# The experts' second biases as one bf16 product of 96 exact parts, placed behind the last expert pair

### What does this kernel compute?

```python
out = tokens
for e in range(E):                                  # E = 8, tokens 6250 x 256
    h = gelu(tokens @ w1[e] + b1[e], approximate=False)
    y = h @ w2[e] + b2[e]
    out = out + combine[:, e:e + 1] * y             # combine: two non-zero weights a row
```

### What was edited?

The two factors of the product are each split into three bf16 parts whose sum is the fp32 number. A new VectorE stage `cp` writes the three parts of the router weights, each three times, into 96 columns (24 used of each 32). The biases are loaded nine times into 96 rows and split once, before the attention's key-value blocks are finished. One bf16 product over the 96 rows then gives all nine products of parts. In `ORDER`, `cT` goes from before `f5` to behind `h3`, and `cb2` to behind `y1`. Apart from that the table of block ranges is cut from 128 to 64 columns.

```diff
-           ... h0 h1 h2 rt g2 mh f4 nx y0 cT
-           f5 g3 s0 h3 cb2 y1 s1 g4""".split()
+           ... h0 h1 h2 rt cp g2 mh f4 nx y0
+           f5 g3 s0 h3 cT y1 cb2 s1 g4""".split()
...
-        s_eb2 = sb("b_expert2", [EXP, D])
+        s_eb2 = sb("b_expert2", [CB, D])
+        s_b2p = sb("b_expert2_parts", [CB, D], BF16)
+        cparts = sb("combine_parts", [P, CB], BF16)
+        identb = sb("ident_b", [P, P], BF16)
...
-        ct = sb("combine_t", [EXP, P])
+        ct = sb("combine_t", [CB, P], BF16)
...
-            pool.dma_start(blk_rng[0], coli[:, 0]).then_inc(s_blk_w, 16)
+            pool.dma_start(blk_rng[0], coli[0:BLK, 0]).then_inc(s_blk_w, 16)
...
-                          (s_e1, ew1), (s_e2, ew2), (s_eb2, eb2)))
+                          (s_e1, ew1), (s_e2, ew2),
+                          *((s_eb2[32 * i + EXP * j:32 * i + EXP * (j + 1), :], eb2) for i in range(3) for j in range(3))))
...
-                    "cT": lambda: evac(ct[:, :], b_c[0:EXP, 256:256 + P], d_ct, d_ctT),
+                    "cT": lambda: evac(ct[:, :], ct_ps, d_ct, d_ctT),
...
                 def p_ct():
-                    pe.wait_ge(d_cb[0], at(d_cb, b))
+                    pe.wait_ge(d_cp[0], at(d_cp, b))
                     pe.wait_ge(d_eg[0], at(d_eg, b, 3))
-                    pe.transpose(b_c[0:EXP, 256:256 + P], rt[:, 1, :], identf[:, :]).then_inc(d_ct[0], 1)
+                    pe.transpose(ct_ps, cparts[:, :], identb[:, :]).then_inc(d_ct[0], 1)
                 def p_b2():
                     pe.wait_ge(d_ctT[0], at(d_ctT, b))
-                    pe.matmul(b_c[:, 0:D], ct[:, :], s_eb2[:, :], start=True, stop=True).then_inc(d_cb2[0], 1)
+                    pe.matmul(b_c[:, 0:D], ct[:, :], s_b2p[:, :], start=True, stop=True).then_inc(d_cb2[0], 1)
...
+            def split_b2():
+                dve.wait_ge(s_wload, 16 * 17)
+                _, _, link, close = chain_of(dve, b_chain, 0)
+                for i in range(3):
+                    r = slice(32 * i, 32 * i + 3 * EXP)
+                    for _ in range(i):
+                        link(v.tensor_copy(s_b2p[r, :], s_eb2[r, :]))
+                        link(v.tensor_tensor(s_eb2[r, :], s_eb2[r, :], s_b2p[r, :], ALU.subtract))
+                    link(v.tensor_copy(s_b2p[r, :], s_eb2[r, :]))
+                close()
+
             def kv_blocks():
+                split_b2()
...
+                def combine_parts():
+                    part = [cparts[:, 0:CB].rearrange("p (i r) -> p i r", i=3)[:, :, EXP * a:EXP * (a + 1)] for a in range(3)]
+                    over = lambda t: t.unsqueeze(1).broadcast_to([P, 3, EXP])
+                    dve.wait_ge(d_cb[0], at(d_cb, b))
+                    link(v.tensor_copy(part[0], over(rt[:, 1, :])))
+                    link(v.tensor_tensor(rt[:, 2, :], rt[:, 1, :], part[0][:, 0, :], ALU.subtract))
+                    link(v.tensor_copy(part[1], over(rt[:, 2, :])))
+                    link(v.tensor_tensor(rt[:, 2, :], rt[:, 2, :], part[1][:, 0, :], ALU.subtract))
+                    v.tensor_copy(part[2], over(rt[:, 2, :])).then_inc(d_cp[0], 1)
```

More of the change, by code:

```diff
@@ L28 @@
 GT = 6
+BLK = 64
 NG = CH // GT
@@ L42 @@
 EXP = 8
+CB = 96
 EPS = 1e-5
-D_CHAIN = 57
+D_CHAIN = 61
 M_CHAIN = 9
@@ L64 @@
 ORDER = """q br w0 y2 s2 qphi e0 w1 y3 s3 e1 att a0 e2 e3 k0 e4 f0 w2 k1 a1 attT a2 o w3 k2 w4 w5 f1 a3 a4 x1T k3
-           w6 k4 f1a f1b e5 f2a f2 ob f2b n2 n3 a5 a6 a7 k5 f3 a8 w7 w8 xmT g1 lg mg h0 h1 h2 rt g2 mh f4 nx y0 cT
-           f5 g3 s0 h3 cb2 y1 s1 g4""".split()
+           w6 k4 f1a f1b e5 f2a f2 ob f2b n2 n3 a5 a6 a7 k5 f3 a8 w7 w8 xmT g1 lg mg h0 h1 h2 rt cp g2 mh f4 nx y0
+           f5 g3 s0 h3 cT y1 cb2 s1 g4""".split()
 AHEAD = """br e0 e1 f0 e2 + e3 e4 + e5 f1 k0 f2 + + f3 + k1 f4 + + f5 + k2 + + + k3 + + + k4 + + + k5 + + + g1 + g2 + g3 + g4
@@ L135, in graph_block @@
         tile_rng = nc.dram_tensor("tile_range", (2, NT), F32).ap()
-        blk_rng = nc.dram_tensor("block_range", (3, P), I32).ap()
+        blk_rng = nc.dram_tensor("block_range", (3, BLK), I32).ap()
         rows = sb("gathered_rows", [P, 2, CH, ROW])
@@ L181, in graph_block @@
         zero = acc[:, 0:2 * (P + 1)]
-        ctl = sb("control", [1, 3 * P], I32)
+        ctl = sb("control", [1, 3 * BLK], I32)
         cols = sb("range_cols", [P, 12])
@@ L262, in graph_block @@
         b_c = b_e
+        ct_ps = b_c[0:CB, 256:512].bitcast(BF16)[:, 0:P]
         b_y = [b_d[0], b_a, b_a, b_d[0]]
@@ L349, in graph_block @@
                                           ("xm_transposed", 1), ("xm_t_ready", 1))]
-        d_lg, d_nm, d_re, d_cb, d_ct, d_ctT, d_cb2 = [
-            sig("d_" + n) for n in ("logits_ready", "logit_max_ready", "router_exp_ready", "combine_ready",
+        d_lg, d_nm, d_re, d_cb, d_cp, d_ct, d_ctT, d_cb2 = [
+            sig("d_" + n) for n in ("logits_ready", "logit_max_ready", "router_exp_ready", "combine_ready", "combine_parts_ready",
                                     "combine_transposed", "combine_t_ready", "combine_b2_ready")]
@@ L355, in graph_block @@
         d_chain = sig("d_dve_chain", D_CHAIN)
+        b_chain = sig("b2_split_chain", 9)
         l_chain = sig("late_experts_chain", 2)
@@ L391, in further_chunks @@
                 with eng.Fori(0, NB) as b:
-                    more = eng.value_load(ctl[0:1, bass.ds(b + P, 1)], min_val=0, max_val=NT // CH)
+                    more = eng.value_load(ctl[0:1, bass.ds(b + BLK, 1)], min_val=0, max_val=NT // CH)
                     with eng.If(more > 0):
@@ L516, in further @@
             def further(k, b, c):
-                load_edges(tile_at(b + 2 * P, c * CH), 2, V)
-                spread_dst(b + 2 * P, c * CH, 0, 2, V)
+                load_edges(tile_at(b + 2 * BLK, c * CH), 2, V)
+                spread_dst(b + 2 * BLK, c * CH, 0, 2, V)
                 sp.dma_start(kcur[:, 0, :], knode[:, bass.ds(b, 1), :].rearrange("p b k -> p (b k)")).then_inc(V["key"][2], 16)
@@ L593, in _ @@
             pool.wait_ge(s_blk, 1)
-            pool.dma_start(blk_rng[0], coli[:, 0]).then_inc(s_blk_w, 16)
-            pool.dma_start(blk_rng[1], coli[:, 1]).then_inc(s_blk_w, 16)
-            pool.dma_start(blk_rng[2], coli[:, 2]).then_inc(s_blk_w, 16)
+            pool.dma_start(blk_rng[0], coli[0:BLK, 0]).then_inc(s_blk_w, 16)
+            pool.dma_start(blk_rng[1], coli[0:BLK, 1]).then_inc(s_blk_w, 16)
+            pool.dma_start(blk_rng[2], coli[0:BLK, 2]).then_inc(s_blk_w, 16)
             pool.wait_ge(s_blk_w, 48)
@@ L958, in p_q @@
                     if b == 0:
-                        pe.wait_ge(s_wload, 16 * 9)
+                        pe.wait_ge(s_wload, 16 * 17)
                         pe.wait_ge(s_kvm, 1)
@@ L1089, in _ @@
             v.memset(kself[:, :], 0.0)
+            v.memset(cparts[:, :], 0.0)
+            v.memset(s_b2p[:, :], 0.0)
             v.memset(carry[:, :, :], -BIG)
@@ L1121, in _ @@
             v.tensor_scalar(iota_b[:, :], i_up[:, 0:P], -1.0, None, ALU.add)
+            v.tensor_copy(identb[:, :], identf[:, :])
             v.tensor_scalar(iota8[:, :], i_up[:, 0:EXP], -1.0, None, ALU.add)
@@ L1524, in dense_parts @@
                 parts.update({"qphi": q_phi, "att": attention, "o": norm_1, "ob": beside_ff, "n2": norm_2, "n3": norm_3, "nx": add_normed, "lg": logits,
-                              "rt": router, "cb2": add_b2})
+                              "rt": router, "cp": combine_parts, "cb2": add_b2})
                 return parts
```

### What did one profiled run look like?

The page is one execution under the profiler, slowest core; times in us unless marked ns, Lnnn a source line. Parts: engine busy times, 40 slices in busy tenths (PEclk is TensorE's granted clock), DMA queues, the critical chain, the costliest instruction groups (busy, mean ns, idle before and its releaser), DMA issues.

```text
span 2511.3 us, 46715 instructions
## 1 busy us (share of the span) xinstructions
PE 2388.7 (95%) x14755; PEld 2021.9 (81%) x14756; DVE 1749.6 (70%) x5958; ACT 1733.3 (69%) x5570; POOL 1701.5 (68%) x1782
## 2 busy tenths in 40 slices
PE   6589899999999999999999999999999999999997
PEld 6446688888888888888888888888888888888885
DVE  7344677777777777777777767777777677777753
ACT  4246577776777777777777677777776777777762
POOL 1276377777777777777777777777777777777600
PEclk9999999999999999999999999999999999999998
DMA  8885355555555555555555555555565555555500
GB/s 269 228 282 153 90 167 158 151 172 147 154 170 147 172 151 152 171 147 155 168 147 176 147 153 171 147 159 165 147 177 147 154 169 147 164 160 150 143 11 5
DMA packets 180708, 392.23 MB, mean 156 GB/s; under 512 B 57660, under 2 KB 116136, under 8 KB 173672
## 3 DMA queue, kind: packets, MB, share of 16 engines
q0 software_dynamic: 84880, 257.04, 36.4%
q1 hardware_dynamic: 87608, 117.31, 15.2%
q10 hardware_dynamic: 7968, 14.83, 2.0%
HBM read 367.65 MB, written 21.39 MB: 155 GB/s over the span
## 4 chain that ended last, share of the span: by engine, by line
PE 78%; DVE 16%; issue 3%; DMA 2%; ACT 1%; SPq 0%; DVEq 0%; ACTq 0%
PE bank_agg L912 18%; PE bank_d L1026 11%; PE bank_agg L933 8%; PE bank_d L999 7%; PE bank_d L1006 7%; PE bank_d L933 6%; PE bank_extra L1026 3%; PE bank_d L856 3%; DVE ln_small L1406 3%; PE bank_scores L866 2%; PE bank_d L968 2%; DVE ln_small L1407 2%; PE bank_d L988 2%; DVE ln_small L1395 2%; PE bank_d L975 1%
## 5 line engine op out<-in xcount | busy, mean ns | idle before, releaser
L608 POOL DMA_INDIRECT gathered_rows<-node_table,src_idx x1764 | 1693.1, 960 | 607.5 <-issue 561.9
L912 PE MATMUL bank_agg<-gathered_rows,weights 128*128 128x258 f32 x3528 | 830.4, 385 | 2.9 <-ACT weights L704 2.9
L912 PEld LDWEIGHTS bank_agg<-gathered_rows,weights 128*128 128x128 f32 x3528 | 653.8, 191 | 90.1 <-ACT weights L704 3.7
L715 ACT ACTIVATE far_mask<-iota_b,dst_local_negated 128x128 bf16<-128x128 bf16 x1764 | 540.1, 395 | 23.2 <-DVE dst_local_negated L1255 18.6
L704 ACT ACTIVATE weights<-far_mask,exp_bias 128x128 f32<-128x128 bf16 x1764 | 539.3, 390 | 2.9 <-PE bank_agg L912 2.9
L733 ACT ACTIVATE xn_t<-bank_d 128x256 f32<-128x256 f32 x147 | 56.5, 384 | 378.9 <-PE bank_d L954 378.9
L1026 PE MATMUL bank_d<-xn_t,w_expert 128*128 128x128 f32 x2352 | 288.7, 280 | 0.0
L1026 PEld LDWEIGHTS bank_d<-xn_t,w_expert 128*128 128x128 f32 x2352 | 271.6, 193 | 1.2
L999 PE MATMUL bank_d<-xn_t,w_ff 128*128 128x128 f32 x1568 | 189.3, 279 | 0.9 <-ACT xn_t L733 0.9
L933 PE MATMUL bank_d<-w_expert,h_ff 128*128 128x256 f32 x784 | 190.1, 385 | 0.0
L1276 DVE TENSOR_REDUCE scores<-score_products 128x6 f32<-128x450 f32 x294 | 182.9, 622 | 10.1
(11 more groups left out here) (232 smaller groups left out, 3116.4 us busy)
## 6 DMA issues: line engine op xcount, KB each, us to landing
onehot_t<-dst_row SPq DMA_DIRECT2D x49, 1152.0 KB, 7.5
gathered_rows<-node_table,src_idx POOLq DMA_INDIRECT x1764, 2.8
own_rows<-node_table SPq DMA_DIRECT2D x49, 128.5 KB, 8.1
block_x<-xn_turned SPq DMA_DIRECT2D x49, 128.0 KB, 2.4
xn_t_loaded<-xn_turned SPq DMA_DIRECT2D x49, 128.0 KB, 2.8
block_x<-in_xpad SPq DMA_DIRECT2D x49, 128.0 KB
block_x<-node_table SPq DMA_DIRECT2D x49, 128.0 KB
out<-result SPq DMA_DIRECT2D x49, 128.0 KB
```

The lines of the kernel that those rows point to most:

```text
L608: nc.gpsimd.indirect_dma_start(out=rows[:, par, j, :], out_offset=None, in_=table, in_offset=bass.IndirectOffsetOnAxis(ap=src_i[:, place, ...
L715: ins = nc.scalar.activation(farm[:, j, :], iota_b[:, :], ACT.Abs, bias=ndl[:, j:j + 1])
L912: ins = pe.matmul(b_a[:, 0:n], wgt[:, j % (RING * PT), :], rows[:, par, j, 0:n], start=(j == 0), stop=(j == CH - 1))
```

### How long did it take before?

| | before |
|---|---|
| median of 3 runs | 2514.99 us (2513.03 to 2516.1) |
| the profiled execution | 2513.15 us, span 2511.3 us |
| PE busy | 2388.7 us, 95% |
| DVE busy | 1749.6 us, 70% |
| ACT busy | 1733.3 us, 69% |
| chain that ended last, by engine | PE 78%, DVE 16%, issue 3%, DMA 2%, ACT 1% |
| mean granted TensorE clock | 0.990 |

### What did the forecast say?

TensorE was taken to bound the kernel where the change acts. 2515 us, plus 51 (`y2` 1.05 us later in each of 49 blocks), plus 3 for splitting the biases, gave 2569 us, range 2545 to 2582 us.

### What happened to the run time?

Slower: a run takes 4.4% more time than it did.

| | before | after |
|---|---|---|
| median | 2514.01 us (4 runs) | 2623.04 us (4 runs, 2620.46 to 2624.45) |
| ratio | | 1.0436, 95% interval 1.0423 to 1.045: 109 us slower |
| profiled execution | 2513.15 us, span 2511.3 us | 2624.29 us, span 2622.2 us |
| PE busy | 2388.7 us, 95% | 2403.9 us, 92% |
| chain that ended last | PE 78%, DVE 16%, ACT 1% | PE 61%, DVE 20%, ACT 14% |

The account below looks back on a forecast made before the run.

Parts of the forecast that it names:

- The main cause: Bias product waits for ScalarE's copy behind Gelu, table load and Exp: `y2` 1.05 us later a block, 51 us over 49.
- costs its full time: From the bias product over `y1` to `y2` TensorE has no idle time, so any new wait adds its full length.
- The wait itself: TensorE stands still over 1 us before the bias product; `y2` then waits for `s1`, beginning 1.05 us later each block.
- ScalarE's part: Gelu, table load and one-column Exp end at about 1229.9; the copy takes 0.25 us, done at 1230.15.
- the hand-offs: After the product ends at 1230.35, VectorE's sum (0.42 us) and `s1` (1.00 us) end, hand-offs included, at 1231.9.
- The start: Nine chained operations splitting the biases stand in VectorE's way once, before the first block: about 3 us.
- VectorE's five operations: Five new small VectorE operations fall into time in which VectorE waits for TensorE.
- The way to the other side: ScalarE's copy comes in time, 0.5 us a block is kept: 2490 us; chance of over 0.2% faster 0.07.
- worth its full time: From bias product to `y2`, work TensorE stops doing is saved in full: about 0.5 us a block on its own.

### Why was the prediction right about the direction and wrong about the size?

The prediction was 2569 us, 2545 to 2582, slower with a chance of 0.89; 2623.04 us was measured, which is twice the loss and outside the range. Of the 109 us lost, about 62 are the waits of TensorE for ScalarE's copy and then for VectorE, and 47 are the lower clock behind them.

- **The main cause was named, and it holds.** The bias product was moved to where it has to wait for a copy of ScalarE that stands behind a table load. With the kernel before and only that order, the loss is there in full (2626.83 us). With the changed kernel and only the copy put ahead of the table load it is gone (2505.31 us). In the trace TensorE waited 1.38 us a block for the copy: in one block it had ended `y1` at 1228.2, and the copy began at 1229.26, behind a load of 1.28 us and an Exp of 0.20. Then `y2` waited 0.53 us for `s1`, since VectorE adds the bias product first. The Trainium skill, ScalarE: Activation LUTs, section What ACT_TABLE_LOAD costs, gives about 1283 ns for the load, and here the trace agrees (1283 ns, 49 times); it adds a drain of about 1380 ns for a switch, but here the load began 0.02 us behind the last Gelu and the Exp 0.01 us behind the load, so the measured 1.28 us holds.
- **The step that failed: a new wait "costs its full time", and nothing more.** The sum had no term for the clock. Behind the two idle stretches (1.38 and 0.53 us, between them 1.5 us with the small stages and `q`) the granted clock fell to 0.53 to 0.57 in 27 of 49 blocks, and `y2` took 3.41 to 3.65 us instead of 1.97. With products that nobody reads in the idle time every `y2` took 1.97 us and the ratio went from 1.0436 to 1.025: 47 of the 109 us. The Trainium skill, TensorE: Matmul & The Clock Gate, section What's actually happening, says that the clock is gated to half when the engine has been idle; the trace agrees on the two levels, and here it happened though none of the idle stretches ahead of a slow `y2` was over 1.4 us.
- **The wait itself was mis-sized.** The forecast was that `y2` begins 1.05 us later in each block; measured were 1.33. ScalarE's part was right to within 0.1 us. What was too small was behind it: 0.28 us for the product (0.2 assumed) and the hand-offs of product to sum, sum to `s1` and `s1` to `y2`, 0.14, 0.10 and 0.15 us, where about 0.1 stood for all. These make some 0.4 us, of which 0.12 came back where TensorE had turned the weights before (from the start of `y0` to that of `h3` 2.17 us, now 2.05). The 0.28 left are 13 us over 48 periods.
- **The start** cost 2.4 us, not 3: the idle time of TensorE ahead of the first `q` grew from 2.97 to 5.33 us. The nine splitting operations took 3.2 us (267.69 to 270.91), and filled a wait of VectorE for TensorE that had been 0.81 us long. That the first `q` began only 1.7 us later is chance in what lies ahead of it: with the order alone changed, and no biases to split, it began at 271.26 and not at 272.14.
- **VectorE's five operations** were hidden, as forecast: in one block they ran from 1220.38 to 1221.45, and TensorE turned their result at 1226.19 without a wait.
- **The way to the other side** (the copy comes in time and 0.5 us a block are kept, 2490 us) was wrong in its price. With the copy put ahead of the table load it did come in time, and the kernel took 2505.31 us: `y2` still waited 0.54 us a block for `s1`, and the period was 45.35 us against 45.52 before. With the parts alone, in the old places, a block first took 0.78 us less, but the kernel only 3 us less (2508.85). The step that fails there is that what TensorE stops doing is "worth its full time": in the kernel before GpSimd already issued its gathers one behind the other all the time, and with the 36 of a block at 45.70 us they became the bound (VectorE then waited 106.8 us for gathered rows). With one of six gathers left out it went to 2476.58 us. So even a change in the right place had little to gain here.

What stays open is what decides which block falls to the lower clock. The idle time ahead of `y2` was the same where it ran at half clock and where it did not. Open too is why the same 36 gathers took 45.35 us with the copy ahead of the load, 45.52 before and 45.70 with the parts alone.

### What carries over to other kernels?

Before moving a consumer behind another stage, read what stands ahead of its producer on the producer's own engine at the new place; here it was a table load that nobody had to wait for until then. Where TensorE is nearly always busy, price a new wait above its length: look whether idle stretches now come close together, and let the range hold the case that the stage behind them runs at half clock (here it did in 27 of 49 blocks). And before counting a saving on the bounding engine, set the period beside the work of the next one: here GpSimd took 45.52 us to issue the 36 gathers of a block, and the period was 45.52.

### What did the runs show of the hardware that was not expected?

- The clock fell to about half behind idle stretches of only 1.38 and 0.53 us that lay 1.5 us apart, in 27 of 49 blocks; behind one stretch of 0.54 us a block `y2` kept its 1.97 us. Seven small fp32 products a block in the idle time kept it up.
- The mean granted clock of a span is a poor guide to the time: two executions of the changed kernel with 0.957 and 0.973 took 2624.29 and 2624.45 us, and one of the kernel with the parts in the old places had 0.972 at 2509.63 us. In the profiled executions the differences lie mostly in the first 130 us (from 60 to 130 us 0.93 before, 0.56 after, 0.58 with the parts alone).
- One gather of 128 rows keeps GpSimd busy for 0.95 us, and the next begins 0.30 us later, but about one in ten takes longer (up to 1.29 us). So the time to issue 36 of them differed from kernel to kernel: 45.35, 45.52 and 45.70 us.
